# The image's row transform: the two halves of each unit stored from two queues instead of one

## The chip, the cores and the metric

The kernel runs on one core of a Trainium2 chip. The metric is the time of one execution on the device, in microseconds (us); lower is better. It is a median over several executions. Beside those there is one execution under the hardware profiler, and all rows below come from it. The engines are named as in the profile: PE (TensorE), with PEld for its weight loads, DVE (VectorE), ACT (ScalarE), POOL (GpSimd) and SP (SyncE). SP computes nothing here; it issues transfers. A row "SPq" or "ACTq" is the instruction by which SP or ACT issues a DMA transfer, and the transfer itself is then made by the core's 16 DMA engines.

## The reference, cut to what matters

An image `x` of 4 samples, 128 x 128 pixels and 16 channels goes through four layers, each added to its input. The first and the last are convolutions over the whole image with rational filters, written with Fourier transforms:

```python
def _L0_conv_ref(x, h0, numerators, denumerator):
    ...
    H_full = h0 + H_cc
    X = jnp.fft.rfft2(x, s=(2 * l1, 2 * l2), axes=(-3, -2))
    Y = jnp.einsum('...hwi,ijhw->...hwj', X, H_full)
    y = jnp.fft.irfft2(Y, s=(2 * l1, 2 * l2), axes=(-3, -2))
    return y[..., :l1, :l2, :]
...
x = x + _L0_conv_ref(_gn(x), L0_conv_h0, L0_conv_numerators, L0_conv_denumerator)
x = x + _L1_conv_ref(_gn(x), ...)
x = x + _L2_conv_ref(_gn(x), L2_conv_filters, L2_conv_bias)
x = x + _L3_conv_ref(_gn(x), L3_conv_h0, L3_conv_numerators, L3_conv_denumerator)
```

`_gn` is a normalisation over groups of two channels. The change lies in the transform of the normalised image along one axis (the row transform), which is made once for the first layer and once for the last.

## The kernel before, in words

The program is a chain of stages, each a block of its own: all engines meet at a barrier between two stages. `build` calls them in order: `build_filters`, then for the first layer `spectrum`, `convolve` and `back_to_image`, then the patch layers, `local_conv`, and for the last layer `spectrum`, `convolve` and `back_to_image` again. So `spectrum` runs twice, once from about 800 us on and once from about 3,314 us on.

`spectrum` first loads the image (the first time only) and a few constants, takes the moments of each group and then works on 32 units. Unit u is one channel (i = u // 2) and one of two sets of 64 frequencies (par = u % 2). For each channel:

- PE transposes the image's four samples into `turn` (line L570), up to four channels ahead;
- DVE normalises them into `cols` (L549);
- PE multiplies `cols` with the table `fwd_w` for each par into `freq[par]` (L592), two buffers in PSUM, each of which must have been emptied by ACT two units earlier;
- ACT copies `freq` into one of four slots of the SBUF tensor `rows` (L562). Partitions 0 to 63 of `rows` hold the real half of the unit, partitions 64 to 127 the imaginary half;
- SP stores both halves into the DRAM tensor `spectrum_dram`, with two transfers of 64 partitions each (L514).

The slot of unit u is `u % 4`. Before ACT writes it, for u from 4 on, it waits until both stores of unit u - 4 have landed; the two stores of a unit count on one semaphore, `stored[u % 4]`. At the end SP waits on the four semaphores until everything has landed (L517), and the block ends. The next stage, `convolve`, begins with loads from `spectrum_dram`, issued by SP (L627 for filters, L633 for the rows).

Each engine works through its own instructions in program order. On SP the order of the stores is: real half of unit 0, imaginary half of unit 0, real half of unit 1, and so on. In this stage ACT issues no transfer; in `convolve` it stores the products (L771), in the last stage the output (L840).

Of the kernel before, what the change touches and what calls it, by code (L numbers as in the profile page):

```python
# [33 lines left out]
L, FW, B, C = 128, 64, 4, 16  # L34
# [438 lines left out]
def spectrum(nc, image, source, scratch, const, tag):  # L473

    with ExitStack() as ctx:
# [13 lines left out]
        rows = sb("rows", [128, 4, B, 2, HALF + LAGS])  # L489
# [8 lines left out]
        turn_ready, cols_ready, freq_ready, rows_ready = sem("turn_ready"), sem("cols_ready"), sem("freq_ready"), sem("rows_ready")  # L498
        stored = [sem(f"stored{k}") for k in range(4)]
        block = ctx.enter_context(nc.Block())  # L500

        @block.sync
        def _(sp):
            if source is not None:
                for b in range(B):
                    sp.dma_start(image[:, b], source[b]).then_inc(image_in[b], 16)
            sp.dma_start(ident[:], const["ident"]).then_inc(consts_in, 16)
            sp.dma_start(average[:], const["average"]).then_inc(consts_in, 16)
            sp.dma_start(fwd_w[:], const["fwd_w"]).then_inc(consts_in, 16)
            for u in range(2 * C):  # L510
                i, par = u // 2, u % 2
                sp.wait_ge(rows_ready, u + 1)
                for part in range(2):
                    sp.dma_start(scratch["spectrum"][part, i, par * FW:(par + 1) * FW],  # L514
                                 rows[part * FW:(part + 1) * FW, u % 4].rearrange("p b q t -> p (b q t)")).then_inc(stored[u % 4], 16)
            for k in range(4):
                sp.wait_ge(stored[k], 16 * 2 * (2 * C // 4))  # L517

# [34 lines left out]
        @block.scalar  # L553
        def _(act):
            act.wait_ge(var_ready, 1)
            act.wait_ge(zeroed, 1)
            nc.scalar.activation(std[:], var[:], ACT.Sqrt, bias=eps[:, 0:1]).then_inc(std_ready, 1)
            for u in range(2 * C):
                act.wait_ge(freq_ready, u + 1)
                if u >= 4:  # L560
                    act.wait_ge(stored[u % 4], 32 * (u // 4))
                nc.scalar.activation(rows[:, u % 4, :, :, LAGS:], freq[u % 2][:].rearrange("p b (t q) -> p b q t", q=2), ACT.Copy).then_inc(rows_ready, 1)  # L562

        @block.tensor
        def _(pe):
# [1049 lines left out]
def build(nc, io, const, out):  # L1615

    scratch = {
        "filters": nc.dram_tensor("filters_dram", (GROUPS, 128, 8, 2, 256), F32, kind="Internal").ap(),
        "spectrum": nc.dram_tensor("spectrum_dram", (2, C, L, B * ROW), F32, kind="Internal").ap(),
        "products": nc.dram_tensor("products_dram", (L, C, 2, B * L), F32, kind="Internal").ap(),  # L1620
        "patches": nc.dram_tensor("patches_dram", (2, 128, 8, N), F32, kind="Internal").ap(),
    }
    build_filters(nc, io, scratch, const)
    with nc.sbuf_tensor("mean1", [128, B], F32) as mean, nc.sbuf_tensor("rstd1", [128, B], F32) as rstd:
        with nc.sbuf_tensor("raw_weights", [128, 2, 8, 512], F32) as raw:
            with nc.sbuf_tensor("image0", [128, B, L, C], F32) as image:
                spectrum(nc, image, io["x"], scratch, const, "s0_")
                convolve(nc, 0, raw, scratch, "c0_")
                back_to_image(nc, image, None, scratch, const, "b0_")
                to_patches(nc, io, image, mean, rstd, raw, scratch, const, "tp_")  # L1630
            for half in range(2):
                patch_mixer(nc, io, half, mean, rstd, raw, scratch, const)
    with nc.sbuf_tensor("image1", [128, B, L, C], F32) as image:
        local_conv(nc, io, image, scratch, const, "l_")
        spectrum(nc, image, None, scratch, const, "s3_")
        with nc.sbuf_tensor("spare", [128, 2, 8, 512], F32) as spare:
            convolve(nc, 1, spare, scratch, "c3_")
        back_to_image(nc, image, out, scratch, const, "b3_")
# [45 lines left out]
```

## Time and profile before

| what | value |
|---|---|
| time, median of 3 executions | 3887.09 us (3882.94 to 3890.22) |
| the profiled execution's own time | 3887.99 us |
| its span, first to last instruction | 3886.2 us |
| PE busy | 3490.1 us (90% of the span) |
| ACT busy | 1775.5 us (46%) |
| DVE busy | 1512.4 us (39%) |
| POOL busy | 1534.4 us (39%) |
| the two runs of the row transform's units, first ACT copy to last store issued | about 822 to 864 us and 3,332 to 3,373 us |

How to read it: busy shares are averages over stages that have different limits. The two stretches that the change touches are together about 2% of the span, so what happens in them is to be read from rows of these stretches, not from the shares.

### The profile page before, as it was taken

To read this page: it belongs to the slowest core of one execution; us is meant where nothing else is said; L and a number is where in the kernel's file an instruction comes from. 1 tells how busy PE (TensorE), PEld (TensorE's weight loads), DVE (VectorE), ACT (ScalarE), POOL (GpSimd) and SP (SyncE) were. 2 spreads that over 40 slices of the span, in tenths; PEclk is the share of its full clock that TensorE was granted. 3 is DMA by queue.
4 is the path that set the end of the run, shared out by engine and by line. 5 is a ranking of instruction groups with operands and counts; after the bars stand their busy time and mean duration, and the time that the engine had idled before them with its cause. 6 is when DMAs were issued, how large, how long until landed. Compare 5 with 4: busy or idle time off the path is not lost. (4 is left out here: it accounts for less than half of the span.)

```text
span 3886.2 us, 94591 instructions
## 1 busy us (share of the span) xinstructions
PE 3490.1 (90%) x40648; PEld 2924.7 (75%) x40648; DVE 1512.4 (39%) x1831; ACT 1775.5 (46%) x1815; POOL 1534.4 (39%) x1130
## 2 busy tenths in 40 slices
PE   8999999958999769999798989999989896599997
PEld 8999989828999757777487766777568773399996
DVE  7666666431111133444544453343454344401111
ACT  2445545425655235555443435555444340355551
POOL 6666666306666113434143003433235000166560
PEclk9999999979999989999899989999999998799998
DMA  2344444478777541221122442122121435677775
GB/s 68 113 141 141 141 137 138 147 194 202 185 184 180 125 146 65 86 87 43 51 101 70 119 117 86 46 84 86 44 65 65 108 86 100 145 200 182 184 183 145
DMA packets 278455, 465.55 MB, mean 120 GB/s; under 512 B 36186, under 2 KB 115300, under 8 KB 276716
## 3 DMA queue, kind: packets, MB, share of 16 engines
q1 hardware_dynamic: 266332, 439.43, 41.1%
q10 hardware_dynamic: 11792, 21.12, 1.5%
q8 instruction: 279, 4.57, 0.5%
q14 instruction: 52, 0.43, 0.0%
HBM read 343.03 MB, written 114.29 MB: 118 GB/s over the span
## 5 line engine op out<-in xcount | busy, mean ns | idle before, releaser
L675 PE MATMUL c_acc<-c_shifted,c_filt 128*32 128x192 f32 (+8 forms) x16384 | 578.1, 295 | 68.6 <-DVE c_filt L739 52.0
L675 PEld LDWEIGHTS c_acc<-c_shifted,c_filt 128*32 128x32 f32 x16384 | 563.8, 167 | 79.7 <-issue 76.1
L706 POOL TENSOR_TENSOR c_filt<-c_filt 64x2048 f32<-64x2048 f32 x64 | 357.8, 5591 | 600.1 <-DMA c_filt<-filters_dram 600.1
L242 PE MATMUL f_ab<-f_taps_ab,f_table 65*128 (+1 forms) x2080 | 299.6, 305 | 18.2 <-DMA f_table<-const_taps 7.4
L242 PEld LDWEIGHTS f_ab<-f_taps_ab,f_table 65*128 65x128 f32 x2080 | 280.6, 216 | 31.4 <-issue 22.5
L1327 POOL TENSOR_TENSOR v_normed<-store,rstds 128x512 f32<-128x512 f32 x64 | 164.0, 2581 | 274.4 <-ACT v_affine L1346 181.2
L1176 POOL TENSOR_TENSOR sums<-sums,store 128x512 f32<-128x512 f32 x64 | 176.7, 2761 | 230.8 <-DVE store L1119 230.8
L760 ACT ACTIVATE c_filt<-c_filt 64x1024 f32<-64x1024 f32 (+2 forms) x128 | 247.1, 1930 | 43.5 <-DMA c_filt<-filters_dram 35.2
L761 ACT ACTIVATE c_filt<-c_filt 64x1024 f32<-64x1024 f32 (+2 forms) x128 | 253.4, 1980 | 0.0
L721 DVE TENSOR_TENSOR c_both<-c_acc,c_odd 128x256 f32<-128x256 f32 x64 | 31.1, 486 | 570.8 <-ACT c_odd L766 570.8
L132 PE MATMUL q_acc_q<-xn,q_w_q 128*128 128x512 f32 x512 | 204.9, 400 | 39.1 <-DVE xn L127 39.1
L123 ACT ACTIVATE o_w<-o_raw 128x1024 fp32r<-128x1024 f32 x64 | 131.1, 2048 | 220.5 <-PE o_acc L134 189.2
L409 DVE RECIPROCAL f_rec<-f_mag 128x256 f32<-128x256 f32 (+1 forms) x144 | 228.5, 1587 | 1.7 <-POOL f_mag L436 1.1
L132 PE MATMUL o_acc<-o_u,o_w 128*128 128x512 f32 x512 | 204.9, 400 | 23.0 <-DVE o_u L127 23.0
L132 PE MATMUL q_acc_k<-xn,q_w_k 128*128 128x512 f32 x512 | 208.6, 407 | 13.1 <-ACT q_whole L1069 13.1
L132 PE MATMUL v_v_ps<-xn,v_w 128*128 128x512 f32 x512 | 201.0, 393 | 18.6 <-DVE v_w L127 18.6
L127 POOL TENSOR_TENSOR q_src_q<-q_whole,q_src_q 128x512 fp32r<-128x512 f32 x64 | 90.8, 1419 | 305.6 <-ACT q_whole L1069 305.6
L269 PE MATMUL f_mid<-f_inv_h,f_spec 128*64 128x128 f32 x1024 | 207.6, 286 | 3.8 <-POOL f_spec L462 3.8
L127 DVE TENSOR_TENSOR o_w<-o_raw,o_w 128x1024 fp32r<-128x1024 f32 x64 | 128.8, 2012 | 203.1 <-ACT o_u L123 203.1
L270 PE MATMUL f_mid<-f_inv_h,f_spec 128*64 128x128 f32 x1024 | 207.6, 286 | 0.0
L272 PE MATMUL f_mid<-f_inv_h,f_spec 128*64 128x128 f32 x1024 | 203.6, 282 | 0.0
L271 PE MATMUL f_mid<-f_inv_h,f_spec 128*64 128x128 f32 x1024 | 203.6, 282 | 0.0
(185 smaller groups left out, 8570.4 us busy)
## 6 DMA issues: line engine op xcount, KB each, us to landing
c_shifted<-spectrum_dram SPq DMA_DIRECT2D x256, 270.0 KB, 4.1
filters_dram<-f_stage SPq DMA_DIRECT2D x128, 512.0 KB, 4.1
c_filt<-filters_dram SPq DMA_DIRECT2D x256, 256.0 KB, 4.9
raw_weights<-in_L_conv_Wk SPq DMA_DIRECT2D x16, 2048.0 KB, 8.5
raw_weights<-in_L_conv_Wv SPq DMA_DIRECT2D x16, 2048.0 KB, 8.6
o_raw<-in_L_conv_Wout SPq DMA_DIRECT2D x128, 256.0 KB, 3.7
f_table<-const_taps SPq DMA_DIRECT2D x120, 260.0 KB
raw_weights<-in_L_conv_Wq SPq DMA_DIRECT2D x15, 2048.0 KB, 8.6
```

The lines of the kernel that those rows point to most:

```text
L127: return eng.tensor_tensor(out, src, high.bitcast(F32), ALU.subtract)
L132: pe.matmul(out, w[0], x[0], start=first, stop=False)
L242: mm = nc.tensor.matmul(ab[blk % 2][:, k, part], table[:, blk % 2, k, part], taps_ab[:, q], start=True, stop=True)
L269: nc.tensor.matmul(lo, re, inv_h[:, 0], start=True, stop=False)
L270: nc.tensor.matmul(hi, im, inv_h[:, 0], start=True, stop=False)
L271: nc.tensor.matmul(lo, im, inv_h[:, 2], start=False, stop=True)
L272: mm = nc.tensor.matmul(hi, re, inv_h[:, 1], start=False, stop=True)
L409: nc.vector.reciprocal(rec[:, s, 0:f], mag[:, s, 0:f]).then_inc(rec_ready, 1)
L675: mm = nc.tensor.matmul(acc[k % 2][phase][32 * s:32 * s + 32, 0:B, LAGS * kb:HALF], filt[:, k, phase, :, :, 4 * kb + s].rearrange("p j c - ...
L706: nc.gpsimd.tensor_tensor(filt[0:64, k, SUM], filt[0:64, k, EVEN], filt[0:64, k, ODD], ALU.add).then_inc(filt_summed, 1)
L760: nc.scalar.activation(filters_of(k, phases, 1, 0, first), filters_of(k, phases, 0, 1, first), ACT.Copy, scale=-1.0)
L761: nc.scalar.activation(filters_of(k, phases, 1, 1, first), filters_of(k, phases, 0, 0, first), ACT.Copy).then_inc(turned, 1)
```

## The change

SP now stores only the real half of each unit. The imaginary half is stored by ACT: after the copy of unit u, ACT issues the imaginary store of unit u - 1, and after the loop that of the last unit. What is moved, where it goes, the slots, the semaphores and their counts stay as they were.

```diff
@@ spectrum, SP
             for u in range(2 * C):
                 i, par = u // 2, u % 2
                 sp.wait_ge(rows_ready, u + 1)
-                for part in range(2):
-                    sp.dma_start(scratch["spectrum"][part, i, par * FW:(par + 1) * FW],
-                                 rows[part * FW:(part + 1) * FW, u % 4].rearrange("p b q t -> p (b q t)")).then_inc(stored[u % 4], 16)
+                sp.dma_start(scratch["spectrum"][0, i, par * FW:(par + 1) * FW],
+                             rows[0:FW, u % 4].rearrange("p b q t -> p (b q t)")).then_inc(stored[u % 4], 16)
@@ spectrum, ACT
+            def store_imaginary(u):
+                i, par = u // 2, u % 2
+                act.wait_ge(rows_ready, u + 1)
+                act.dma_start(scratch["spectrum"][1, i, par * FW:(par + 1) * FW],
+                              rows[FW:2 * FW, u % 4].rearrange("p b q t -> p (b q t)")).then_inc(stored[u % 4], 16)
+
             for u in range(2 * C):
                 act.wait_ge(freq_ready, u + 1)
                 if u >= 4:
                     act.wait_ge(stored[u % 4], 32 * (u // 4))
                 nc.scalar.activation(rows[:, u % 4, :, :, LAGS:], freq[u % 2][:].rearrange("p b (t q) -> p b q t", q=2), ACT.Copy).then_inc(rows_ready, 1)
+                if u:
+                    store_imaginary(u - 1)
+            store_imaginary(2 * C - 1)
```

On SP, in `spectrum` between the last load of a constant and the jump to the next stage, the difference between the two programs is this (64x544 is one half of a unit: 64 partitions of 544 fp32 numbers):

```order
 L508 DMA s_average<-const_average 128x128
 L509 DMA s_fwd_w<-const_fwd_w 128x256
-L514 DMA spectrum_dram<-s_rows 64x544 x64
+L513 DMA spectrum_dram<-s_rows 64x544 x32
 L475 UNCONDITIONAL_BRANCH
```

The row of 64 stores in a run has become one of 32: every second store has left SP's queue.

On ACT, from the start of the stage to its first stores, the difference is this (L556 is the square root of the variance, L568 the copy into `rows`, L561 the store of an imaginary half):

```order
-L557 ACT_TABLE_LOAD
-L557 ACTIVATE s_std<-s_var,s_eps 128x32
-L562 ACTIVATE s_rows<-s_freq 128x8x64 x32
+L556 ACT_TABLE_LOAD
+L556 ACTIVATE s_std<-s_var,s_eps 128x32
+L568 ACTIVATE s_rows<-s_freq 128x8x64 x2
+L561 DMA spectrum_dram<-s_rows 64x544
+L568 ACTIVATE s_rows<-s_freq 128x8x64
+L561 DMA spectrum_dram<-s_rows 64x544
```

The 32 copies ran without anything between them; now two copies come first, then stores and copies alternate, and two stores stand at the end.

## Rows read from the trace of the kernel before

**Rows 1.** Waits, us total, times, longest: 815 to 880; last row 3322 to 3400.

```profile
ACT s_rows L562 <- DMA spectrum_dram<-s_rows: 15.7, 23, 0.9
...
PEld s_freq L592 <- ACT s_rows L562: 10.3, 15, 0.9
...
ACT s_rows L562 <- DMA spectrum_dram<-s_rows: 15.6, 23, 1.2
```

**Rows 2.** The waits of SP's own queue, the same stretch.

```profile
SPq L514 <- ACT s_rows L562: 22.7, 6, 20.7
SPq L517 <- DMA spectrum_dram<-s_rows: 1.8, 2, 1.2
```

**Rows 3.** Line L514 from 833 to 864.5 us: ns min/median/max, first and last start.

```profile
L514 SPq DMA_DIRECT2D spectrum_dram<-s_rows x49: 594/598/610, 832.9 to 863.8; - x49
...
DMA to landing us min/median/max: 2.4/2.4/2.6
```

**Rows 4.** Timeline of ACT: start, duration, and idle time before with its releaser.

```profile
825.19 0.60 ACT L562 ACTIVATE s_rows<-s_freq 128x512 f32<-128x512 f32 x1 [0.71 <-PE s_freq L592]
827.36 0.60 ACT L562 ACTIVATE s_rows<-s_freq 128x512 f32<-128x512 f32 x1 [0.71 <-PE s_freq L592]
831.69 0.60 ACT L562 ACTIVATE s_rows<-s_freq 128x512 f32<-128x512 f32 x1 [0.71 <-PE s_freq L592]
832.68 0.60 ACT L562 ACTIVATE s_rows<-s_freq 128x512 f32<-128x512 f32 x1 [0.39 <-DMA spectrum_dram<-s_rows]
...
861.14 0.60 ACT L562 ACTIVATE s_rows<-s_freq 128x512 f32<-128x512 f32 x1 [0.67 <-DMA spectrum_dram<-s_rows]
```

**Rows 5.** Windows: busy us by engine (instructions), granted clock, DMA share, GB/s.

```profile
833.00:843.00 10.00, 9.73 (x33) 4.71 (x32) 5.59 (x17) 4.46 (x8) 0.00 (x0) 1.00 0.96 217
3846.00:3860.00 14.00, 13.72 (x115) 13.53 (x114) 5.05 (x8) 0.00 (x0) 0.00 (x0) 0.93 1.07 224
3876.00:3884.00 8.00, 2.57 (x24) 2.38 (x22) 1.37 (x2) 0.00 (x0) 0.00 (x0) 0.87 1.02 422
```

**Rows 6.** DMA issues on the page: line, count, KB each, median us to landing.

```profile
spectrum_dram<-s_rows SPq DMA_DIRECT2D x128, 136.0 KB, 2.4
b_prod<-products_dram SPq DMA_DIRECT2D x32, 512.0 KB, 20.8
out_dram<-image ACTq DMA_DIRECT2D x4, 1024.0 KB
```

**Rows 7.** Line L633 from 867 to 881 us, loads one behind the other.

```profile
L633 SPq DMA_DIRECT2D c_shifted<-spectrum_dram x8: 603/604/606, 870.2 to 877.4; - x8
...
DMA to landing us min/median/max: 8.9/9.0/9.6
```

**Rows 8.** Line L771, stores that ACT issues: all, then the last alone.

```profile
L771 ACTq DMA_DIRECT2D products_dram<-raw_weights x32: 347/347/414, 905.5 to 1320.9; - x32
...
DMA to landing us min/median/max: 2.0/3.9/4.2
...
L771 ACTq DMA_DIRECT2D products_dram<-raw_weights x1: 347/347/347, 1320.9 to 1320.9; - x1
...
DMA to landing us min/median/max: 2.0/2.0/2.0
```

**Rows 9.** Timeline of ACT around one of these stores.

```profile
904.63 1.71 ACT L760 ACTIVATE c_filt<-c_filt 64x1024 f32<-64x1024 f32 x1 [0.85 <-POOL c_filt L706]
905.52 0.41 ACTq L771 DMA_DIRECT2D products_dram<-raw_weights  x1
906.19 2.35 ACT L761 ACTIVATE c_filt<-c_filt 64x1024 f32<-64x1024 f32 x1
```

**Rows 10.** Timeline of PEld: a unit's two passes, then the next transposes.

```profile
826.73 0.19 PEld L592 LDWEIGHTS s_freq<-s_cols,s_fwd_w 128*128 128x128 f32 x1 [0.24 <-ACT s_rows L562]
827.16 0.19 PEld L592 LDWEIGHTS s_freq<-s_cols,s_fwd_w 128*128 128x128 f32 x1 [0.24 <-issue]
827.59 0.19 PEld L570 LDWEIGHTS s_turn<-s_ident,image 128*128 128x128 f32 x1 [0.24 <-issue]
```

**Rows 11.** Line L1395, loads to 64 partitions that SP issues two at a time.

```profile
L1395 SPq DMA_DIRECT2D o_raw<-in_L_conv_Wout x128: 466/469/598, 2113.5 to 3195.3; - x128
```

## The prediction, made before the change was run

> **What bounds the kernel now.** The whole kernel is bound by PE, but the change touches two stretches of some 42 us each, and there I read first who waits for whom, then the two queues, then the rate of the transfers.
>
> In the first pass ACT waits 23 times, 15.7 us in all, for a store out of `rows`, and PE in turn waits for ACT; the second pass shows the same 23 waits with 15.6 us [rows 1]. So the stores are last in the chain. The ACT timeline shows where this begins. Up to unit 8 PE releases ACT, and every second copy comes 2.17 us after the last but one (825.19 for unit 2, 827.36 for unit 4, and (831.69 - 827.36) / 2 = 2.17 again), 1.083 us per unit [rows 4]. From unit 9 (832.68) on a landing store releases it, and from there to unit 31 (861.14) a unit takes 28.46 / 22 = 1.294 us [rows 4].
>
> What limits the stores: SP's queue waited for ACT six times, 22.7 us, of which 20.7 us is the start of the stage, so about 2 us afterwards [rows 2]. SP issues without a pause: 49 stores from 832.9 to 863.8 us are 30.9 / 48 = 0.644 us each, of which 0.598 us is the issue itself [rows 3]. Two of them are 1.288 us, the pace above. That SP and not the DMA engines sets it is seen in the landing: 2.3 or 2.4 us from issue, never above 2.6 [rows 3]. If transfers queued up, landings would grow, since the four slots let eight stores be open. SP's issues are not held back by a queue of transfers either: eight loads of 128 partitions left SP at 0.604 us each although they landed only after 9.0 us [rows 7].
>
> But the DMA engines are close behind. A half is 64 x 544 x 4 = 139,264 bytes; one per 0.644 us is 216 GB/s, and the window shows 217 GB/s with a DMA share of 0.96 [rows 5]. The other transfers of 64 partitions behave alike: `b_prod` (L811), whose loads go to partitions 0 to 63 and 64 to 127 in turn from SP's one queue and wait in line (20.8 us to land), moves 224 GB/s with a full share [rows 5, 6]. The output, 128 partitions at once, moves 422 GB/s [rows 5, 6]. So one half of the partitions at a time seems to be good for about 220 GB/s, and both for about twice that.
>
> **The change part by part.**
>
> *Issue.* 32 of 64 issues per pass leave SP. It has one per unit: at most 0.644 us. ACT gets one per unit. Its price is not in the trace for this shape. From below: 0.347 us, which ACT takes for a store of 128 partitions [rows 8]; from above: SP's 0.598 us [rows 3]. Between them lie loads to 64 partitions that SP issues with pauses, 0.469 us [rows 11]; I take that. It costs ACT's copies nothing as long as ACT's sequencer issues while the engine works: an issue ran from 905.52 to 905.93 inside a copy that ran from 904.63 to 906.34, though in program order it stands behind the next copy, which started at 906.19 [rows 9]. If this cover is gone, ACT needs 0.60 + 0.60 + some 0.1 us of gaps, 1.30 us per unit: the present pace, no gain. Behind the issue in ACT's queue stands only the next copy, and PE waits for that.
>
> *The new order.* ACT issues the imaginary store of u - 1 after the copy of u, so this store starts about one unit later than now, and the slot of u - 1 is needed by unit u + 3. Three units must hold one issue delay and one landing: 0.05 us if the issue lies inside the copy, 0.65 us if behind it, plus 2.4 us, i.e. 2.45 to 3.05 us, 0.82 to 1.02 us per unit. That is just under PE's 1.083 us, so the wait for a slot should be gone, with little to spare. What is late next is PE.
>
> *The transfers.* At PE's pace a unit of 278,528 bytes per 1.083 us wants 257 GB/s. Whether that is to be had when both halves are under way from two queues is the open question; no row shows two queues each on its own half. From below: 217 GB/s, as now. From above: 422 GB/s, as the output. I take it that the two mix well enough for 257 GB/s, since each engine then has packets of both halves to work on at any moment, whereas now it is given one half after the other. The Trainium skill speaks against this (DMA: Bandwidth & Descriptors, Rules for kernel authors): two transfers to disjoint halves of the partitions should not be expected to overlap, because both use all 16 engines. Its page SBUF — State Buffer, in the section on hitting both halves with two DMAs, gives 6% more than one alone; 1.06 x 217 = 230 GB/s would make the estimate 8.91 MB / 230 = 38.7 us instead of 41.1, some 2.4 us less per pass and 4.8 us in all. The `b_prod` row agrees with it for one queue.
>
> *Sum for a pass.* From unit 9 to unit 31 at PE's pace: 22 x 1.083 = 23.8 us instead of 28.46, 4.6 us less. The last eight units have no transposes beside them and need only two passes of 0.43 us (826.73, 827.16, 827.59) on PE [rows 10]: 8 x (1.083 - 0.86) = 1.8 us more at best, and half of that, 0.9, is what I take, because slots at up to 1.02 us per unit are then nearest. So 5.5 us (4.6 to 6.4). Then the end: now the last copy starts at 861.14, the last store is issued at 863.8 and lands 2.5 us later [rows 3, 4], 5.2 us after the copy's start. Afterwards both stores of unit 31 start when the copy is done: 0.65 + 2.4 to 3.0 us, 3.05 to 3.65, a gain of 1.6 to 2.1 us; I take 1.7. Together 7.2 us (6.2 to 8.5), in two passes 14.4 (12.4 to 17). Nothing gives it back: a barrier and loads follow.
>
> **The rivals.**
>
> *The halves do not mix.* The DMA engines then stay at 217 to 224 GB/s. The 64 stores of a pass, 8.91 MB, take 41.1 or 39.8 us instead of 64 x 0.644 = 41.2. The gain is 0.1 to 1.4 us per pass, up to 3 us in all: 3885 to 3888 us. For it: the share of 0.96 and the `b_prod` row. Against it: both have one queue. This case turns into the forecast at some 239 GB/s: a gain of 0.2% is 7.8 us, 3.9 us per pass, and 8.91 MB / (41.2 - 3.9) = 239. That is also what the rule of the Trainium skill's page DMA: Bandwidth & Descriptors would make of the time.
>
> *Two queues issue no faster than one.* If SP and ACT took turns in issuing, 64 x 0.644 us would stay: 3888 us. Against it: ACT's 32 stores took 0.347 us, the longest 0.414, amid SP's loads of 0.6 us [rows 7, 8].
>
> *ACT's stores land late (slower).* The last of ACT's product stores, alone, landed after 2.0 us; the median of all, amid SP's loads, is 3.9 [rows 8]. If the imaginary store lands after 3.9 us as well, three units take 0.65 + 3.9 = 4.55 us, 1.52 us per unit. Units 4 (827.36, [rows 4]) to 31 then take 27 x 1.52 = 41.0 us instead of 33.8, and the end gives back 0.65 us: 6.5 us per pass, 13 us in all, 3901 us. It decides from a landing of about 3.7 us on, with the issue behind the copy; with the issue inside the copy it would take 4.2 us. Against it: those loads had 5 to 9 us of work queued, and here SP can have no more than four stores open.
>
> **How the numbers follow.** The forecast gets 0.56, the halves that don't mix 0.29, the issue in turns 0.05, the late landing 0.10. The profiled execution took 3888.0 us; less 14.4 that is 3873.6, and since the median shown is 0.9 us lower, 3872.7: 3873 us. Its own range is 3870 to 3877. The whole range goes up to the cases without change with the scatter of the runs before, 3889, and down to 17 us less with 3 us of scatter, 3867; it leaves out the slower case. About 0.2%, 7.8 us, is what a measurement tells from no change. Faster by more than that: 0.55, since a weak mixing can fall short of it; within it: 0.36; slower: 0.09.
>
> **What would show it.** In the changed trace the copies from unit 9 on should be 1.08 us apart and be released by PE, with ACT's waits for stores nearly gone; the stores' window should show over 250 GB/s; ACT's issues should lie inside its copies at 0.35 to 0.6 us; landings should stay under 3 us. If instead the rate stays near 220 GB/s and landings grow to 3 us and more with SP's queue idle, the halves don't mix and I am wrong. If ACT's copies start only after its issues, the cover was missing.

## The result, and the profile after

| | before | changed |
|---|---|---|
| median, 9 executions each on one chip | 3886.58 us (3882.31 to 3892.01) | 3870.22 us |
| ratio | | 0.9963, 95% interval 0.9950 to 0.9976 |
| the same pair on a second chip | 3889.58 us | 3878.62 us, ratio 0.9968 (0.9957 to 0.9980) |
| span of the profiled execution | 3886.2 us | 3863.9 us |

By the ratios the kernel became faster by 14.4 us on the first chip (0.0037 x 3886.6) and by 12.4 us on the second; the two medians alone lie 16.4 and 11.0 us apart, and single executions of one kernel differ by some 10 us. Eight of the nine executions lie between 3865.72 and 3878.01 us; one took 11,874.95 us and is left out of the ratio. The two profiled spans differ by 22.3 us, more than the medians, so a part of that difference has another place than the change.

The part that the change made is read from marks around each pass: the square root of the variance (`s_std`) ahead of the units, and SP's first load of the next stage behind them. First the two marks of the first pass before, then after (timeline rows: start, duration, engine, line):

```profile
818.00 0.32 ACT L557 ACTIVATE s_std<-s_var,s_eps 128x32 f32<-128x32 f32 x1 [17.76 <-DVE s_var L541]
...
867.21 2.96 SPq L627 DMA_DIRECT2D c_filt<-filters_dram  x4
```

```profile
818.19 0.32 ACT L556 ACTIVATE s_std<-s_var,s_eps 128x32 f32<-128x32 f32 x1 [17.09 <-DVE s_var L540]
...
861.53 3.13 SPq L636 DMA_DIRECT2D c_filt<-filters_dram  x4
```

That is 49.21 us before and 43.34 after, 5.9 less. The second pass took 48.74 before (3327.39 to 3376.13) and 43.24 after (3312.24 to 3355.48), 5.5 less. Together 11.4 us; in the profile of the repeated run on the second chip the passes took 43.51 and 42.48 us, 12.0 less. The rest of the 22.3 us lies in stages that the change does not touch. The convolution behind the first pass, from SP's first filter load to the load of `b_inv_w`, took 456.7 us before (867.21 to 1323.94), 451.3 after (861.53 to 1312.84), and 458.6 in the repeated run (862.54 to 1321.16): that differs from execution to execution.

Who waits for whom in the first pass of the changed kernel (total us, times, longest), to be set against [rows 1, 2]:

```profile
ACT s_rows L568 <- PE s_freq L601: 19.5, 31, 4.0
...
ACT s_rows L568 <- DMA spectrum_dram<-s_rows: 0.4, 1, 0.4
```

```profile
SPq L513 <- ACT s_rows L568: 39.3, 32, 20.0
SPq L516 <- DMA spectrum_dram<-s_rows: 2.4, 2, 1.8
```

In this pass ACT waited for a store 23 times; now once. It is PE that releases its copies, and SP's queue waits for each unit instead of running behind. The two stores in the steady part (833 to 855 us), first ACT's line, then SP's, each with its landings (the time from issue until the transfer has arrived):

```profile
L561 ACTq DMA_DIRECT2D spectrum_dram<-s_rows x22: 473/473/483, 832.9 to 854.8; - x22
...
DMA to landing us min/median/max: 2.3/2.5/3.0
```

```profile
L513 SPq DMA_DIRECT2D spectrum_dram<-s_rows x21: 466/467/467, 833.5 to 854.6; - x21
...
DMA to landing us min/median/max: 2.3/2.4/2.7
```

An issue costs ACT 0.473 us. SP's fell from 0.598 us [rows 3] to 0.467, since none stands directly behind another any more. The number of stores under way is not the reason: in the changed kernel about 2.4 / 0.54 = 4.4 are open at a time, in the kernel before about 2.4 / 0.644 = 3.7. The timeline of ACT shows the issue inside the copy, both starting at the same moment, and the last copy of the pass 4.3 us earlier than in [rows 4]:

```profile
833.75 0.60 ACT L568 ACTIVATE s_rows<-s_freq 128x512 f32<-128x512 f32 x1 [0.26 <-PE s_freq L601]
833.76 0.47 ACTq L561 DMA_DIRECT2D spectrum_dram<-s_rows  x1
835.06 0.60 ACT L568 ACTIVATE s_rows<-s_freq 128x512 f32<-128x512 f32 x1 [0.71 <-PE s_freq L601]
835.07 0.47 ACTq L561 DMA_DIRECT2D spectrum_dram<-s_rows  x1
835.92 0.60 ACT L568 ACTIVATE s_rows<-s_freq 128x512 f32<-128x512 f32 x1 [0.26 <-PE s_freq L601]
...
856.89 0.60 ACT L568 ACTIVATE s_rows<-s_freq 128x512 f32<-128x512 f32 x1 [0.41 <-DMA spectrum_dram<-s_rows]
```

From 833.75 to 835.92, two units, are 2.17 us: PE's pace of 1.083 us per unit, in which [rows 4] began and which it then lost. The windows (busy us by engine, granted clock, DMA share, GB/s) answer to the first of [rows 5]:

```profile
834.00:844.00 10.00, 10.00 (x38) 5.45 (x37) 6.60 (x20) 5.40 (x10) 0.00 (x0) 1.00 0.92 252
844.00:854.00 10.00, 10.00 (x33) 4.89 (x32) 4.33 (x13) 5.72 (x11) 0.00 (x0) 1.00 0.93 264
```

217 GB/s have become 252 to 264, with a smaller DMA share than before (0.92 and 0.93 instead of 0.96): the share of 0.96 did not say that the DMA engines could move no more.

### The profile page after: what moved, and what is told of

Read it like the earlier page. It is cut to its first block and busy times, and to the rows that moved or that the text cites. A ratio compares the mean times of both kernels' runs of the same rounds, so it can differ in the third digit from the quotient of the medians.

```text
span 3863.9 us, 94591 instructions
## 1 busy us (share of the span) xinstructions
PE 3478.7 (90%) x40648; PEld 2921.1 (76%) x40648; DVE 1510.7 (39%) x1831; ACT 1775.7 (46%) x1815; POOL 1534.8 (40%) x1130
```

## The experiments

Two things were mixed in the change: SP issues half as much, and the two halves of the partitions come from two queues. The theory of the forecast was that SP's issue is the limit and that the DMA engines, close behind, need the two queues. The rival was that only the issue counts. An edit is shown against the changed kernel, where nothing else is said. Ratios are to the kernel before on the same chip; the first four runs shared one chip, the next four another (the one of the repeated change, 0.9968), the next two a third, the last two a fourth.

| run | median us | ratio (95%) |
|---|---|---|
| both queues store the lower half | 3896.94 | 1.0011 (0.9998 to 1.0024) |
| all stores from ACT | 3895.08 | 1.0005 (0.9994 to 1.0017) |
| one queue, half the issues, 8 slots | 3879.66 | 0.9969 (0.9959 to 0.9980) |
| units by turns on the two queues | 3881.60 | 0.9978 (0.9967 to 0.9990) |
| the change again | 3878.62 | 0.9968 (0.9957 to 0.9980) |
| the change with 8 slots | 3877.17 | 0.9969 (0.9957 to 0.9982) |
| the kernel before with 8 slots | 3893.46 | 1.0014 (1.0003 to 1.0025) |
| the change without the lag of one unit | 3883.49 | 0.9984 (0.9972 to 0.9995) |
| the change, products loaded from two queues | 3867.29 | 0.9927 (0.9903 to 0.9950) |
| the change, products from one queue in smaller pieces | 3872.77 | 0.9936 (0.9915 to 0.9957) |
| the change, products from two queues in smaller pieces | 3864.36 | 0.9930 (0.9914 to 0.9947) |
| the change, products loaded from two queues, again | 3866.57 | 0.9940 (0.9920 to 0.9960) |

**Both queues on the same half.**

```diff
                 act.dma_start(scratch["spectrum"][1, i, par * FW:(par + 1) * FW],
-                              rows[FW:2 * FW, u % 4].rearrange("p b q t -> p (b q t)")).then_inc(stored[u % 4], 16)
+                              rows[0:FW, u % 4].rearrange("p b q t -> p (b q t)")).then_inc(stored[u % 4], 16)
```

> Like the changed kernel, but ACT's stores read partitions 0 to 63 too: both queues store the real half, and the imaginary half is left out of the result. Issues, bytes and waits stay; only the mixing of the two halves of the partitions is gone. My theory (each half of the partitions gives about 220 GB/s, and the change gains since its two queues work on different halves): the stores are held to 215 to 225 GB/s, a unit takes 278,528 bytes / 220 = 1.27 us again, ACT waits for stores as before, and the time goes back to 3883 to 3888 us, ratio 0.999 to 1.000. Rival (only SP's issue was the limit): 1.083 us per unit and some 252 GB/s stay, ratio about 0.996.

Measured: the gain is gone. The window of this run shows 204 GB/s with a DMA share of 0.98, ACT waits for stores 22 times again, and landings of SP's stores are at 3.8 us instead of 2.4. From `s_std` to the next stage the passes took 53.8 and 52.6 us, longer than in the kernel before (49.2 and 48.7):

```profile
834.00:844.00 10.00, 9.33 (x31) 4.24 (x29) 4.92 (x15) 4.14 (x8) 0.00 (x0) 1.00 0.98 204
```

```profile
ACT s_rows L568 <- DMA spectrum_dram<-s_rows: 17.3, 22, 1.3
```

So there is a limit of about 204 GB/s for transfers that touch 64 partitions only, with the same issues, queues and bytes that move 252 to 264 GB/s when they touch both halves. Taking SP's issue away is worth nothing if both queues use one half. The issues grow too where the stores land late: between 833 and 855 us SP's took 0.770 us in the median and up to 1.062, though a pause stands ahead of each.

**All stores from ACT.**

```diff
-            for u in range(2 * C):
-                i, par = u // 2, u % 2
-                sp.wait_ge(rows_ready, u + 1)
-                sp.dma_start(scratch["spectrum"][0, i, par * FW:(par + 1) * FW],
-                             rows[0:FW, u % 4].rearrange("p b q t -> p (b q t)")).then_inc(stored[u % 4], 16)
...
-                act.dma_start(scratch["spectrum"][1, i, par * FW:(par + 1) * FW],
-                              rows[FW:2 * FW, u % 4].rearrange("p b q t -> p (b q t)")).then_inc(stored[u % 4], 16)
+                for part in range(2):
+                    act.dma_start(scratch["spectrum"][part, i, par * FW:(par + 1) * FW],
+                                  rows[part * FW:(part + 1) * FW, u % 4].rearrange("p b q t -> p (b q t)")).then_inc(stored[u % 4], 16)
```

> All 64 stores of a pass are issued by ACT, two per unit, SP issues none. One queue as before, but another one, and ACT's copies must share the sequencer with them. My theory: ACT's issues stand back to back at about 0.6 us, so a unit takes 1.25 to 1.35 us, and the time is 3884 to 3893 us, ratio 0.9995 to 1.0015. Rival (the gain comes from ACT's queue as such, its stores are cheaper to issue at 0.473 us): 2 x 0.5 = 1.0 us per unit of issue, so PE's 1.083 us stays and the time is about 3872 us, ratio 0.996.

Measured: as my theory had it. The copies are 1.30 us apart (836 to 861 us in its timeline), hardly any of them waits for a store, and of each pair of issues the first takes about 0.52 us and the second, directly behind it, about 0.62; landings are unchanged:

```profile
L557 ACTq DMA_DIRECT2D spectrum_dram<-s_rows x31: 478/613/627, 833.8 to 853.5; - x31
...
DMA to landing us min/median/max: 2.3/2.4/2.5
```

ACT's queue has no better price. An issue directly behind another one costs 0.6 us on either engine. The passes took 52.4 and 51.5 us, some 3 us more than in the kernel before.

**One queue, half the issues.** One transfer takes one half of two units; `rows` has 8 slots. The edit, cut to SP's stores, is against the kernel before.

```diff
...
-            for u in range(2 * C):
-                i, par = u // 2, u % 2
-                sp.wait_ge(rows_ready, u + 1)
+            for i in range(C):
+                sp.wait_ge(rows_ready, 2 * i + 2)
                 for part in range(2):
-                    sp.dma_start(scratch["spectrum"][part, i, par * FW:(par + 1) * FW],
-                                 rows[part * FW:(part + 1) * FW, u % 4].rearrange("p b q t -> p (b q t)")).then_inc(stored[u % 4], 16)
+                    sp.dma_start(scratch["spectrum"][part, i].rearrange("(k p) n -> p k n", k=2),
+                                 rows[part * FW:(part + 1) * FW, 2 * (i % 4):2 * (i % 4) + 2].rearrange("p k b q t -> p k (b q t)")).then_inc(stored[i % 4], 16)
...
```

> All stores from SP, but one transfer takes one half of two units of a channel (64 partitions x 2 x 544 numbers), so SP has 32 issues per pass instead of 64; rows has 8 slots instead of 4, so that a pair of units never waits for its slot because of the larger grain. Issue is now far from a limit, the halves still alternate in one queue. My theory: the DMA engines, busy at 217 to 224 GB/s, bind at 1.24 to 1.28 us per unit; a little is won at the start and at the end; 3880 to 3887 us, ratio 0.9985 to 1.000. Rival (only SP's issue was the limit, one queue would have sufficed): about 1.083 us per unit, over 250 GB/s, ratio about 0.996.

Measured: my theory fell, the rival holds. With SP's single queue and the halves in turn the stretch reaches PE's pace and the same rate as with two queues:

```profile
834.00:844.00 10.00, 10.00 (x40) 5.68 (x39) 6.01 (x19) 5.64 (x10) 0.00 (x0) 1.00 0.89 257
844.00:854.00 10.00, 10.00 (x33) 4.82 (x32) 5.10 (x16) 5.65 (x10) 0.00 (x0) 1.00 0.87 261
```

ACT waits for no store at all. So the halves need not come from two queues: 257 GB/s, above the 204 of one half, means that stores of 272 KB, one directly behind the other in one queue, are under way together. An issue of this size took 0.595 us even after a pause, but there are half as many. The run changes the number of issues and the size of a transfer at once; whether one queue with stores of 136 KB would reach this rate if its issues cost less is not tested. The passes took 44.80 and 43.63 us from `s_std` to the next stage, 4.4 and 5.1 less than before. The larger last transfer costs about 1.8 us at the end, 6.3 and 6.4 us from the last copy to the next stage instead of 4.6 and 4.5 in the changed kernel.

**Units by turns.** SP stores both halves of even units, ACT both halves of odd ones.

```diff
...
-            for u in range(2 * C):
+            for u in range(0, 2 * C, 2):
...
-                sp.dma_start(scratch["spectrum"][0, i, par * FW:(par + 1) * FW],
-                             rows[0:FW, u % 4].rearrange("p b q t -> p (b q t)")).then_inc(stored[u % 4], 16)
+                for part in range(2):
+                    sp.dma_start(scratch["spectrum"][part, i, par * FW:(par + 1) * FW],
+                                 rows[part * FW:(part + 1) * FW, u % 4].rearrange("p b q t -> p (b q t)")).then_inc(stored[u % 4], 16)
...
-            def store_imaginary(u):
+            def store_odd(u):
...
-                act.dma_start(scratch["spectrum"][1, i, par * FW:(par + 1) * FW],
-                              rows[FW:2 * FW, u % 4].rearrange("p b q t -> p (b q t)")).then_inc(stored[u % 4], 16)
+                for part in range(2):
+                    act.dma_start(scratch["spectrum"][part, i, par * FW:(par + 1) * FW],
+                                  rows[part * FW:(part + 1) * FW, u % 4].rearrange("p b q t -> p (b q t)")).then_inc(stored[u % 4], 16)
...
-                if u:
-                    store_imaginary(u - 1)
-            store_imaginary(2 * C - 1)
+                if u and u % 2 == 0:
+                    store_odd(u - 1)
+            store_odd(2 * C - 1)
```

> Two queues, but not one for each half: SP stores both halves of the even units, ACT (one copy later) both halves of the odd ones. Each queue alternates between the halves, and has the same number of issues as in the changed kernel. My theory (packets of both halves must be at hand at any moment): two issues stand in a row, so the queues can drift to the same half as well as to different ones; I expect a part of the gain, 1.09 to 1.20 us per unit, ratio 0.996 to 0.9985. Rival (only the issue counts): all of the gain, 1.083 us, ratio 0.996. Rival (a queue must keep to one half): 1.27 us, ratio 0.9995 to 1.000.

Measured: 0.9978, and 245 GB/s, a part of the gain as expected. But the passes took 47.87 and 45.43 us, with 12 and 13 of the copies waiting for stores. What holds it (two issues in a row on ACT, or both queues at times on one half) stays open.

**The change again, and with 8 slots.**

> The changed kernel once more, on the chip of the next three runs, so that they can be compared with it. My theory: ratio 0.9955 to 0.9975 to the kernel before; copies 1.083 us apart and released by PE, hardly a wait of ACT for stores, about 255 GB/s in the stretch.

```diff
-        rows = sb("rows", [128, 4, B, 2, HALF + LAGS])
+        rows = sb("rows", [128, 8, B, 2, HALF + LAGS])
...
-                if u >= 4:
-                    act.wait_ge(stored[u % 4], 32 * (u // 4))
+                if u >= 8:
+                    act.wait_ge(stored[u % 8], 32 * (u // 8))
...
```

> The changed kernel with 8 slots in rows instead of 4. If the slots still cost something (ACT waited for stores three times, 2.7 us in both passes of the changed kernel, and in one of them PE was late by it), up to 3 us are to be won: ratio to before 0.995 to 0.997, ACT without any wait for stores. Rival (the slots cost nothing): the same as the changed kernel within 1 us.

Measured: 0.9968 and 0.9969. ACT has no wait for stores left with 8 slots, and the time is the same. In the changed kernel the slots cost nothing that can be measured, as the rival had it.

**The kernel before with 8 slots.** The same edit, made on the kernel before.

> The kernel before with 8 slots instead of 4, all stores from SP one by one. This is the control of the run with half the issues, which had 8 slots too. My theory (SP's issue at 0.644 us per store is the limit): ACT's copies run ahead for four more units and then wait as before, the last store is issued at the same moment; ratio 0.9995 to 1.0005, SP's stores still 0.644 us apart, 217 GB/s. Rival (the slots were the limit): 1.083 us per unit and ratio about 0.997.

Measured: no gain (1.0014, if anything a loss, of open cause). The copies of the first pass run at PE's pace but for two waits for a store, 2.4 us together, near the end, and still SP's stores come one by one to the end of the stage:

```profile
834.00:844.00 10.00, 10.00 (x38) 5.45 (x37) 6.45 (x20) 5.37 (x9) 0.00 (x0) 1.00 0.96 218
```

```profile
L514 SPq DMA_DIRECT2D spectrum_dram<-s_rows x49: 594/597/1472, 832.9 to 864.6; - x49
...
DMA to landing us min/median/max: 2.4/2.4/3.6
```

(864.6 - 832.9) / 48 = 0.66 us each, a single issue of 1.472 us included, 218 GB/s, and 10.9 us from the last copy to the next stage. With 8 slots up to 16 stores could be open, and still the median landing stays at 2.4 us: the stores do not queue up behind the issue. So neither the slots nor PE are the limit of the kernel before, and the gain of the run with half the issues does not come from its 8 slots. It comes with the fewer, larger transfers.

**Without the lag.**

```diff
-                if u:
-                    store_imaginary(u - 1)
-            store_imaginary(2 * C - 1)
+                store_imaginary(u)
```

> The changed kernel, but ACT stores the imaginary half of a unit right behind that unit's own copy, not behind the next one. The store's wait for the copy now holds ACT's queue until the copy is done: 0.60 copy + 0.05 + 0.47 issue = 1.12 us per unit at least, a little over PE's 1.083 us. If ACT does not overlap the issue with the next copy, a unit takes 1.12 to 1.2 us, 1 to 3 us per pass more than the changed kernel, of which about 0.6 us comes back at the end; ratio 0.9965 to 0.998. Rival (the issue costs nothing on ACT either way): the same as the changed kernel.

Measured: 0.9984, half of the gain is lost by the ratio; the passes of this profile took 47.3 and 48.5 us, only 2.2 us less than in the kernel before, together, instead of 12.0. A unit takes 1.23 us, a little more than expected, and the timeline shows copy and issue one behind the other:

```profile
832.53 0.60 ACT L568 ACTIVATE s_rows<-s_freq 128x512 f32<-128x512 f32 x1 [0.63 <-PE s_freq L599]
833.16 0.50 ACTq L561 DMA_DIRECT2D spectrum_dram<-s_rows  x1
833.76 0.60 ACT L568 ACTIVATE s_rows<-s_freq 128x512 f32<-128x512 f32 x1 [0.63 <-ACT s_rows L568]
```

0.60 copy, 0.03, 0.50 issue, 0.10 until the next copy. Storing the unit before is what lets ACT issue under a copy. The window of this run shows one thing more:

```profile
834.00:844.00 10.00, 9.91 (x33) 4.49 (x32) 5.66 (x17) 4.96 (x9) 0.00 (x0) 1.00 0.73 227
```

Here both halves of a unit are issued at the same moment, from two queues, and 227 GB/s cost a DMA share of 0.73. In the kernel before, where one queue issues a half 0.64 us after the other, 217 GB/s cost 0.96 [rows 5]. So the DMA engines spent less time on the same bytes where both halves came together.

**The same step at another place.** In the stage behind each convolution SP loads the products in 16 pieces of 512 KB, lower and upper half in turn, from one queue; issue is no limit there. Three runs split these loads, on top of the change: over two queues, into pieces of 256 KB, and both.

```diff
+        def load_half(eng, c):
+            for quarter in range(QUARTERS):
+                for par in range(2):
+                    eng.dma_start(prod[FW * c:FW * (c + 1), quarter, par].rearrange("p j b h -> p j (b h)"),
+                                  scratch["products"][FW * par:FW * (par + 1), 4 * quarter:4 * quarter + 4, c]).then_inc(prod_in[quarter], 16)
...
-            for quarter in range(QUARTERS):
-                for par in range(2):
-                    for c in range(2):
-                        sp.dma_start(prod[FW * c:FW * (c + 1), quarter, par].rearrange("p j b h -> p j (b h)"),
-                                     scratch["products"][FW * par:FW * (par + 1), 4 * quarter:4 * quarter + 4, c]).then_inc(prod_in[quarter], 16)
+            load_half(sp, 0)
...
+            load_half(act, 1)
```

> The changed kernel, with the same step in another place: in the stage behind the convolution the 16 loads of 512 KB each, which go to partitions 0 to 63 and 64 to 127 in turn and which SP issued alone, are split over two queues, the loads to the lower half from SP, those to the upper half from ACT. There issue was never the limit (20.8 us to land), and one queue moved 224 GB/s. My theory, as in the forecast (two queues on different halves mix): over 350 GB/s, a quarter of the products lands in 5 to 6 us instead of 9, PE (7.4 us a quarter) becomes the limit; the first quarter lands 5 to 6 us earlier and the three waits of PE of 1.5 to 3 us each go, 9 to 12 us less per pass: ratio to before 0.991 to 0.993. Rival (the halves were mixed by one queue as well, as the run with half the issues shows for stores, and 224 GB/s has another cause): ratio 0.996 to 0.997 as for the change alone.

```diff
                 for par in range(2):
-                    for c in range(2):
-                        sp.dma_start(prod[FW * c:FW * (c + 1), quarter, par].rearrange("p j b h -> p j (b h)"),
-                                     scratch["products"][FW * par:FW * (par + 1), 4 * quarter:4 * quarter + 4, c]).then_inc(prod_in[quarter], 16)
+                    for j in (0, 2):
+                        for c in range(2):
+                            sp.dma_start(prod[FW * c:FW * (c + 1), quarter, par, j:j + 2].rearrange("p j b h -> p j (b h)"),
+                                         scratch["products"][FW * par:FW * (par + 1), 4 * quarter + j:4 * quarter + j + 2, c]).then_inc(prod_in[quarter], 16)
...
```

> The changed kernel, with those loads left on SP's queue but cut in two: 256 KB each (64 partitions of two rows of 2 KB), lower half, upper half, lower half and so on, 32 issues of some 0.62 us per pass. The run with half the issues showed one queue mixing the halves with stores of 272 KB. If the grain decides, these loads now move more than 224 GB/s, up to 350, and most of what the two queues would win is won here too: ratio 0.992 to 0.995. Rival (one queue holds loads to one half at a time whatever their size): about 220 GB/s, ratio 0.996 to 0.997 as for the change alone.

The third of these runs puts the inner loop over j into `load_half`, and the fourth is the first one again:

> The two steps of the last two runs together, on top of the changed kernel: the products loaded from two queues, one for each half, in pieces of 256 KB. In the run with 512 KB pieces the two queues began at 216 GB/s and came to 360 only after some 10 us. If the size of the pieces decides when the halves begin to mix, the rate is over 300 GB/s from the start here, PE starts the quarter 2 to 4 us earlier per pass, ratio to before 0.990 to 0.992. Rival (queues begin in step whatever the size): as with 512 KB pieces, ratio about 0.993.

> The products loaded from two queues in pieces of 512 KB once more, on the chip of the run beside it: ratio to before 0.991 to 0.994; the rate again 216 GB/s in the first 5 us of loads and over 350 from the tenth on. If the slow start was chance, the first PE of the stage comes 1 to 4 us earlier than 12.6 us behind the first load.

Measured, in windows of 5 us from some 2 us behind the first load on. First one queue with 512 KB pieces (the change again), then one queue with 256 KB pieces:

```profile
1323.00:1328.00 5.00, 0.00 (x0) 0.00 (x0) 0.00 (x0) 0.00 (x0) 0.00 (x0) 0.50 1.00 207
1328.00:1333.00 5.00, 0.00 (x0) 0.00 (x0) 0.00 (x0) 0.00 (x0) 0.00 (x0) 0.50 1.08 212
1333.00:1338.00 5.00, 3.50 (x16) 3.53 (x17) 0.00 (x0) 0.00 (x0) 0.00 (x0) 0.50 1.08 213
```

```profile
1323.00:1328.00 5.00, 0.00 (x0) 0.00 (x0) 0.00 (x0) 0.00 (x0) 0.00 (x0) 0.50 1.04 248
1328.00:1333.00 5.00, 0.00 (x0) 0.00 (x0) 0.00 (x0) 0.00 (x0) 0.00 (x0) 0.50 1.07 238
```

Then two queues with 512 KB pieces (the repeated run), and two queues with 256 KB pieces:

```profile
1317.88:1322.88 5.00, 0.00 (x0) 0.00 (x0) 0.00 (x0) 0.00 (x0) 0.00 (x0) 0.50 1.01 213
1322.88:1327.88 5.00, 0.00 (x0) 0.00 (x0) 0.00 (x0) 0.00 (x0) 0.00 (x0) 0.50 1.06 322
1327.88:1332.88 5.00, 4.55 (x29) 4.58 (x30) 0.69 (x1) 0.00 (x0) 0.00 (x0) 0.67 1.06 366
```

```profile
1322.25:1327.25 5.00, 0.00 (x0) 0.00 (x0) 0.00 (x0) 0.00 (x0) 0.00 (x0) 0.50 0.99 246
1327.25:1332.25 5.00, 0.25 (x1) 0.28 (x2) 0.00 (x0) 0.00 (x0) 0.00 (x0) 0.50 1.06 327
1332.25:1337.25 5.00, 5.00 (x35) 5.00 (x36) 0.74 (x2) 0.00 (x0) 0.00 (x0) 0.74 1.06 359
```

One queue gives 207 to 213 GB/s, smaller pieces on one queue 238 to 248, two queues 322 to 366 after a slow start.

From the load of `b_inv_w` to PE's last product of the stage the passes took 50.68 and 49.39 us in the repeated change, 46.38 and 47.54 with small pieces, 43.14 and 43.12 (again: 42.61 and 42.46) with two queues, 41.93 and 41.34 with both. PE then runs without a gap once it has begun. The first PE product came 13.3 us after the load of `b_inv_w` in the repeated change, 12.6 and 12.45 with two queues, 11.75 with both: of the 5 to 6 us that I expected at the start, two queues alone bring 1. Of both steps together I had expected over 300 GB/s from the start; the first window shows 246, and the ratio, 0.9930, is the one that the rival had.

The three runs with two queues beat the kernel before (0.993 and 0.994) and, by these ratios, the changed one (0.9963 and 0.9968), which ran on other chips. Among the three the intervals don't decide, and that of the single queue in small pieces, 0.9936, is too wide to tell it from them; its stage is 4.3 and 1.9 us shorter than in the repeated change, against 7.5 and 6.3 for two queues, where I had expected most of it.

## Why the prediction was right, and where it was not

The forecast was 3873 us, 14.4 us less (bounds 12.4 to 17); the ratios stand for 14.4 and 12.4 us, and the two profiles' passes for 11.4 and 12.0. That the first ratio stands for the very 14.4 us of the forecast is luck: the passes, which alone the forecast adds up, gave 2 to 3 us less, just below its bounds. Point by point:

- *SP's issue sets the pace.* Right. The kernel before with 8 slots stays at 0.66 us per store with copies far ahead, the same issues from ACT cost the same, and half the issues on the same queue give the gain. One support of it was too general: that SP's issues are not held back by transfers in line, read from one row of loads [rows 7], does not hold for stores on one half, 0.770 us in the run with both queues there.
- *ACT issues under its copies, at 0.469 us.* Right: 0.473 us, starting with the copy. The run without the lag shows the case without this cover, 1.23 us per unit where I had reckoned 1.30.
- *The slots just suffice.* Right: one wait of 0.4 us in the first pass, 2.3 us in two waits in the second (0.4 and 3.0 in the repeated run), and 8 slots bring nothing.
- *PE is late next.* Right: 1.083 us per unit, 31 copies of the first pass and 29 of the second released by PE.
- *The transfers.* The outcome was right, 252 to 264 GB/s for the 257 wanted, but the reason failed. I wrote that the engines would mix the halves because each then has packets of both, "whereas now it is given one half after the other". The run with half the issues moved 257 to 261 GB/s from one queue, one half after the other. So the second queue was not needed for the rate. What bound the kernel before at 217 GB/s was the pace of the issues. A DMA share of 0.96 beside 217 GB/s, and the nearness to the `b_prod` row [rows 5], made me take the DMA engines to be nearly full, and the expectation for that run went wrong by the same reading. A part of the reason stands: the limit of one half by itself is real, 204 GB/s with both queues on it, not the 220 that I had read, and where both halves were issued together from two queues the share fell to 0.73.
- *The rule against it.* The Trainium skill's advice not to expect two transfers to disjoint partition halves to overlap (DMA: Bandwidth & Descriptors, Rules for kernel authors) does not hold for this kernel: loads of the two halves from two queues moved 322 to 366 GB/s where one queue moved 212. The trace agrees with the rule only for the first 5 us of these loads, 213 GB/s, and for one queue with 512 KB pieces. The measurement decides.
- *The sum for a pass* was mis-sized: 7.2 us, measured 5.9 and 5.5. The units from 9 to 31 took 23.14 us (833.75 to 856.89) instead of 28.46, 5.3 less for the 5.5 reckoned. The end, from the last copy to the next stage, shrank from 6.07 to 4.64 us, 1.4 for 1.7. The rest is in what I had not in the sum. In the first pass unit 9 started 0.9 us later after unit 0 than before, since PE came to its full clock later: the first three copies took 3.93 us instead of 2.92. From 823 to 825 us the granted clock was 0.50 (1.2 GHz) after and 0.84 in the mean before, and 1.00 (2.4 GHz) in both from 827 us on; in both PE had been busy without a pause since 820.2 to 820.4 us. Over all runs this figure is either 2.6 to 2.9 or 3.9 to 4.3 us in either pass (3.4 once), whatever the kernel. In the second pass a store landed late, after 4.2 us, and one copy waited 1.78 us for it:

```profile
3345.86 0.60 ACT L568 ACTIVATE s_rows<-s_freq 128x512 f32<-128x512 f32 x1 [0.17 <-PE s_freq L601]
3345.87 1.11 ACTq L561 DMA_DIRECT2D spectrum_dram<-s_rows  x1
3348.24 0.60 ACT L568 ACTIVATE s_rows<-s_freq 128x512 f32<-128x512 f32 x1 [1.78 <-DMA spectrum_dram<-s_rows]
```

What delayed that store, and with it ACT's issue of 1.11 us and one of SP's beside it of 1.25, is open.

Of the rivals, "the halves do not mix" and "two queues issue no faster than one" are refuted by the changed kernel's own rows. "ACT's stores land late" shows itself only in a few landings of the second passes, 4.2, 3.8 and 3.7 us here and once 4.2 in the repeated run, and its condition, about 3.7 us as a rule (by its own sum rather 3.6), was met in no pass of the change: the median is 2.5 us.

## What to carry to other kernels

Where a queue issues without a pause and landings stay flat, as here at 2.4 us, take the issue for the limit first, even beside a DMA share of 0.96: give half of the transfers to another engine's queue, or make each transfer twice as large. An issue on ACT cost its copies nothing here only because it did not wait for the copy just ahead of it: issue for the previous unit. Transfers of 64 partitions should have both halves under way together; for the loads that queue up, one queue per half was worth 6 to 8 us per stage here.

## What the runs showed of the hardware that was not expected

- The price of an issue depends on what stands ahead of it: 0.467 us for SP and 0.473 for ACT with a pause, about 0.6 us (SP 0.598, ACT 0.62) directly behind another one, all for 136 KB. For 272 KB it was 0.595 us after a pause too, and it grew to 0.770 in the median where stores on one half landed after 3.8 us.
- Transfers on one half of the partitions: 204 GB/s for stores from two queues. On both halves: at least 264 GB/s for stores (what PE asked for; no ceiling was seen), 366 GB/s for loads from two queues. The same 217 to 227 GB/s took a DMA share of 0.96 with the halves 0.64 us apart on one queue and 0.73 with both issued together from two.
- Loads that queue up on one queue, half by half, moved 212 GB/s in pieces of 512 KB and 238 in pieces of 256 KB.
- Two queues loading different halves begin at 213 GB/s (512 KB pieces) or 246 (256 KB) and pass 350 only from their third window of 5 us on, in three runs alike. Why they begin so slowly is not settled; a DMA share of 0.99 to 1.06 stands beside all these rates.
